# Combined query weights kept in DRAM, stored pair by pair and loaded from there in each step

### Which function is being tuned?

```python
x = x + layernorm(attn(layernorm(x)))        # x: 4 x 512 x 512, 32 heads
x = x + layernorm(ffn(layernorm(x)))         # ffn weights pass through a 16-level quantiser
# attn, low-rank:
q_c = h @ Wq_c.T + bq_c                      # 192 wide
q   = q_c @ Wq_up.T + bq_up                  # per head 128 (nope) + 64 (rope)
kv  = h @ Wkv_c.T + bkv_c                    # 64 (nope) + 64 (rope), shared by the heads
k   = [kv_nope @ Wk_up_head.T, kv_rope]
scores = q @ k.T / sqrt(192);  softmax;  times v;  sum of heads through Wo
```

### What does the change do?

`m_all` (64 KB of each partition) is replaced by a staging area `m_st` for two pairs (slot 0 and 1 in turn), and by `m_rows` in DRAM. SyncE stores each pair once its low part is written; `m_hi` of pair p waits until pair p - 2 has been stored; the steps load `m_now` from `m_rows`. All other SBUF tensors keep their addresses. ScalarE's loop over batches has its first pass written out.

```diff
@@ layout
-    kept = put(shared, [
-        ("m_all", [P, NH, 2, 2, P], F32R),
+    staged = put(shared, [("m_st", [P, 2, 2, 2, 2, P], F32R)])
+    kept = put(KEPT_AT, [                      # KEPT_AT = 90784
...
+        m_rows = nc.dram_tensor("m_rows", (P, NH, 2, 2, P), F32, kind="Internal").ap()
+        m_stored = [sem(f"m_stored{u}") for u in range(2)]
@@ SyncE
+            def store_m(b, i):
+                p = HP * b + i
+                sp.wait_ge(mh_split, p + 1)
+                sp.dma_start(m_rows[:, bass.ds(2 * p, 2), :, :, :],
+                             m["m_st"][:, i % 2, :, :, :, :].bitcast(F32)).then_inc(m_stored[i % 2], 16)
+
             def reload_heads(b, slots=range(HP)):
                 for i in slots:
-                    sp.wait_ge(mh_split, HP * b - HP + i + 1)
+                    store_m(b - 1, i)
                     load_heads(b, i)
@@ load_m
                 sp.dma_start(m["m_now"][:, u, :, :, :, :].bitcast(F32),
-                             m["m_all"][:, bass.ds(2 * g, 2), :, :, :].bitcast(F32)).then_inc(m_loaded[u], 16)
+                             m_rows[:, bass.ds(2 * g, 2), :, :, :]).then_inc(m_loaded[u], 16)
@@ SyncE, after the prelude's loads
             with sp.Fori(2, B) as b:
                 reload_heads(b)
-            sp.wait_ge(mh_split, PAIRS)
+            for i in range(HP):
+                store_m(B - 1, i)
+            for u in range(2):
+                sp.wait_ge(m_stored[u], 8 * PAIRS)
             sp.wait_ge(rope_bias, 1)
             load_m(0, 0, True)
@@ ScalarE, m_hi
                 act.wait_ge(mh_psum, p + 1)
-                dst = m["m_all"][:, bass.ds(2 * p, 2), :, :, :].rearrange("p h a k c -> p (h a) k c")
+                if not (isinstance(p, int) and p < 2):
+                    act.wait_ge(m_stored[u], 8 * (p - u))
+                dst = m["m_st"][:, u, :, :, :, :].rearrange("p h a k c -> p (h a) k c")
@@ ScalarE
-            with act.Fori(0, B - 1) as b:
+            prelude(0)
+            with act.Fori(1, B - 1) as b:
                 prelude(b)
```

More of the change, by code:

```diff
@@ L72 @@
 SBUF_AT, SBUF_END = 16512, 229344
+KEPT_AT = 90784
 def after(engine, semaphore, value):
@@ L126, in layout @@
     ])
+    assert staged <= KEPT_AT
     weights_at = put(shared, [
```

### What does the profiler show before the change?

The page is one execution under the profiler, slowest core; times in us unless marked ns, Lnnn a source line. Parts: engine busy times, 40 slices in busy tenths (PEclk is TensorE's granted clock), DMA queues, the critical chain, the costliest instruction groups (busy, mean ns, idle before and its releaser), DMA issues.

```text
span 1569.2 us, 30011 instructions
## 1 busy us (share of the span) xinstructions
PE 1535.6 (98%) x7604; PEld 1086.8 (69%) x7604; DVE 1229.9 (78%) x3035; ACT 870.7 (55%) x1930; POOL 490.4 (31%) x598
## 2 busy tenths in 40 slices
PE   7989999999999999999999999999979999999997
PEld 6866666666666666666666666666648888878886
DVE  6899999999999999999999999999974552444413
ACT  3456666666666766666667666666633432222211
POOL 0154444444444444444444444444410000000000
PEclk9999999999999999999999999999989999999999
DMA  7332222222223222222222222222423201010000
GB/s 231 94 105 66 94 64 78 82 64 86 73 66 93 64 77 83 64 86 74 67 92 64 80 80 64 90 70 67 123 70 83 81 20 42 1 53 0 27 1 27
DMA packets 107920, 111.52 MB, mean 71 GB/s; under 512 B 36720, under 2 KB 79856, under 8 KB 107888
## 3 DMA queue, kind: packets, MB, share of 16 engines
q1 hardware_dynamic: 107600, 110.32, 23.0%
q10 hardware_dynamic: 288, 0.79, 0.2%
HBM read 63.81 MB, written 13.63 MB: 49 GB/s over the span
## 4 chain that ended last, share of the span: by engine, by line
PE 96%; DVE 3%; ACT 1%; issue 0%; DMA 0%; DVEq 0%; SPq 0%; ACTq 0%
PE banks L371 17%; PE banks L373 16%; PE banks L372 16%; PE banks L470 15%; PE banks L456 15%; PE banks L479 3%; PE banks L448 2%; PE banks L445 2%; PE banks L449 2%; PE banks L447 2%; PE banks L446 2%; PE banks L392 1%; PE banks L501 1%; PE banks L491 1%; PE banks L382 1%
## 5 line engine op out<-in xcount | busy, mean ns | idle before, releaser
L842 POOL TENSOR_TENSOR w_neg<-below,w_neg 128x256 f32<-128x256 f32 x396 | 351.7, 888 | 320.6 <-DVE below L917 315.2
L745 ACT ACTIVATE prob<-banks,negmax 128x512 f32<-128x512 f32 x512 | 355.6, 695 | 170.4 <-DVE negmax L1153 167.5
L726 ACT ACTIVATE prob_t<-banks 128x512 f32<-128x512 f32 x512 | 307.3, 601 | 165.2 <-PE banks L456 152.8
L1153 DVE TENSOR_REDUCE negmax<-banks 128x1 f32<-128x512 f32 x512 | 348.4, 681 | 7.1 <-PE banks L373 1.7
L456 PEld LDWEIGHTS banks<-ident,prob 128*128 128x128 f32 x2048 | 249.3, 140 | 114.1 <-issue 53.2
L456 PE MATMUL banks<-ident,prob 128*128 128x128 f32 x2048 | 310.1, 274 | 2.1 <-ACT prob_t L726 2.0
L470 PE MATMUL banks<-prob_t,c_now 128*64 128x512 f32 x1024 | 247.7, 605 | 0.0
L371 PE MATMUL banks<-kv_lo,qe_hi 128*128 (+1 forms) x512 | 242.9, 474 | 2.9 <-DVE qe_lo L875 2.9
L373 PE MATMUL banks<-kv_hi,qe_hi 128*128 (+1 forms) x512 | 202.2, 395 | 0.0
L372 PE MATMUL banks<-kv_hi,qe_lo 128*128 (+1 forms) x512 | 200.9, 392 | 0.0
L921 DVE TENSOR_TENSOR w_pos<-w_pos,above 128x256 f32<-128x256 f32 x462 | 190.9, 413 | 2.3
(11 more groups left out here) (123 smaller groups left out, 2214.9 us busy)
## 6 DMA issues: line engine op xcount, KB each, us to landing
m_now<-m_all SPq DMA_DIRECT2D x64, 512.0 KB, 3.0
inv_sum<-inv_row SPq DMA_DIRECT2D x128, 128.0 KB, 3.0
w_in<-w_ffn_dram SPq DMA_DIRECT2D x66, 128.0 KB, 2.8
dq<-w_out SPq DMA_DIRECT2D x66, 128.0 KB, 2.6
c_now<-c_rows SPq DMA_DIRECT2D x64, 128.0 KB, 2.5
dq_in<-dq SPq DMA_DIRECT2D x22, 256.0 KB, 2.8
wn_in<-wq_nope_dram SPq DMA_DIRECT2D x16, 256.0 KB, 2.6
wv_now<-wv_upT_dram SPq DMA_DIRECT2D x64, 64.0 KB, 2.0
```

The lines of the kernel that those rows point to most:

```text
L726: act.activation(m["prob_t"][:, u, s, :, t * P:(t + 1) * P], bank(4 + tau % 2).rearrange("p (j q) -> p j q", j=TB), ACT.Copy).then_inc(pro ...
L745: act.activation(m["prob"][:, tau, :], bank(tau % 4), ACT.Exp, bias=m["negmax"][:, tau:tau + 1], accum_out=m["rowsum"][:, u, tau:tau + 1]) ...
L842: pool.tensor_tensor(m["w_neg"][:, :], m["below"][:, i, :], m["minus1"][:, :] if i == 0 else m["w_neg"][:, :], ALU.add).then_inc(pool_step, 1)
L1153: dve.tensor_reduce(m["negmax"][:, tau:tau + 1], bank(tau % 4), AX_X, ALU.max, negate=True).then_inc(max_done, 1)
```

### How long did it take before?

| | |
|---|---|
| time, median of 3 (lowest to highest) | 1577.96 us (1577.94 to 1578.53) |
| profiled execution: time, span | 1571.02 us, 1569.2 us |
| TensorE busy | 1535.6 us, 98% of the span; 96% of the chain of waits that ended last |
| VectorE, ScalarE, GpSimd busy | 78%, 55%, 31% |
| TensorE busy in 25 to 35 us / 88 to 1125 us | 10.00 of 10.00 us / 1032.85 of 1037.00 us |
| DMA rate in 9 to 25 us / 25 to 35 us | 230 GB/s / 288 GB/s |
| `m_now` <- `m_all`, 64 copies of 512 KB, issue to landing | 3.0 us |
| `c_rows` <- `c_nat`, 1 store of 512 KB to DRAM, issue to landing | 2.6 us |
| `x_all` <- x, 3 loads of 1 MB, issue to landing (min, median, max) | 5.3, 5.5, 7.8 us |

### What was expected?

TensorE was taken to bound the kernel, with the loss in the prelude before the steps. The terms 8 + 2 + 1 + 1 = 12 us gave a forecast of 1590 us, range 1584 to 1597 us.

### What happened to the run time?

The kernel now needs 0.96% more time.

| | before | after |
|---|---|---|
| time, median of 5 (lowest to highest), us | 1577.94 (1574.11 to 1578.53) | 1589.81 (1587.90 to 1596.04) |
| profiled execution, us | 1571.02 | 1596.04 |
| span of it, us | 1569.2 | 1594.2 |
| first query matmul in it, us | 86.88 | 111.05 |
| from there to the end, us | 1482.3 | 1483.2 |

The ratio is 1.0096, with a 95% interval of 1.0075 to 1.0118: slower by 0.75 to 1.2%. What the traces show is therefore where the time goes, and the medians are how much of it is typical.

The account below looks back on a forecast made before the run.

Parts of the forecast that it names:

- The steps neither gain nor lose: In the 64 steps, the load of `m_now` from DRAM, asked for a step early, should stay hidden: no gain, no loss.
- The first batch waits for the slot, behind x: 8 us of idle: In the prelude, pair 0's store queues behind x, `m_lo` of the fourth pair is 11 us late, TensorE idles 8 us.
- The first quantiser chunk holds VectorE: 2 us: In the prelude, the chunk is asked for after the late normalisation and holds VectorE about 2 us more.
- Later batches slip: 1 us: In later prelude batches, a 512 KB store needs about 3 us; VectorE slips about 1 us in each, one showing: 1 us.
- The first load of M is late: 1 us: Before the steps, the first `m_now` is issued at 84 us, landed at about 88, wanted at 86.88: 1 us.
- The clock was left out of the sum: A lower clock after the idle stretch, or slower DRAM stores, would push the time to 1597 us.

### Why the prediction held in time, and which terms of its sum did not

The main cause of the slowdown is where the new stores to DRAM stand in SyncE's order during the first 50 us: ScalarE waits for one that stands behind a load of x, and a load that VectorE needs waits behind others. The change took the kernel from 1577.9 to 1589.8 us (ratio 1.0096). With two parts undone, namely a place in SBUF for every pair, so that nothing waits for a store before the steps, and the first batch's four stores moved behind the loads that the second batch needs, it took 1575.9 us beside 1575.2 us for the kernel before (ratio 0.9994, interval 0.9970 to 1.0019), with every store to DRAM and every load from it still there. The first part alone, with the stores where the change puts them, left 1583.3 us beside 1574.7 us, ratio 1.0056. So about half of the loss goes with the wait for the slot (and what the clock does after it), and the other half, once that wait is gone, is the stores standing ahead of a load. The new order with the two slots kept was run in one form alone, the first two stores ahead of the second load of x and the third load of x behind the second batch's weights: ratio 1.0050, as the wait moved to the next batch.

- **The steps neither gain nor lose.** Right. They have 1038.85 and 1039.48 us of TensorE's work in 1043 us, although a load of M takes 3.3 us to land instead of 3.0. Letting the steps load from SBUF again while the stores stayed, with a place for every pair, did not bring the time back (ratio 1.0042, beside 1.0056 with the loads from DRAM).
- **The first batch waits for the slot, behind x: 8 us of idle.** The mechanism is right, the size low. The first store was put at landing at 31 us and the next at 34.5; they landed at 34.9 and about 37.4, and TensorE's idle was 11.62 us. Of the difference about 2.9 us is the late landing, and 1 us is that TensorE was done with its projection at 33.3 us instead of 34.3. The sum let 288 GB/s flow from 24.9 us on, where the trace has 85 and 122 GB/s from 24 to 26 and 26 to 28 us and over 300 from there to 36 us. The store issued at 25.68 us took 9.2 us where a lone store of 512 KB took 2.6. Putting the first two stores ahead of the second load of x let ScalarE's third write of a high part (`m_hi`) start at 21.1 instead of 34.9 us. In the Trainium skill, "DMA: Bandwidth & Descriptors", section "Queues, rings and completion order", each DMA engine consumes the descriptors of a ring in their order; the 9.2 us behind 1 MB of x agree with that.
- **The first quantiser chunk holds VectorE: 2 us.** In the changed kernel this term came to nothing, because the longer slot wait comes first: VectorE never waited for the chunk. The path is there, and came to light once the slot wait was taken away: VectorE waited 4.50 us for the chunk, TensorE was idle 4.03 us, and the kernel stayed 0.56% slow. It was priced as a load issued late; it is also a load queued behind 1 MB of stores.
- **Later batches slip: 1 us.** Mis-sized. In the second batch `m_hi` never waited for a store, since TensorE ran slowly; in the third it waited 1.60 and 2.93 us, and TensorE was idle 2.59 us. When the changed kernel was run again, TensorE was slow in part of the third batch and had no idle there.
- **The first load of M is late: 1 us.** Wrong. It was issued at 104.96 us, a load takes 3.3 us to land, and it was wanted at 111.05 us. Nor was it late where the last batch ran at full clock: with a place for every pair and the first stores moved it was issued at 87.01 and wanted at 91.16 us, and TensorE did not wait for it.
- **The clock was left out of the sum.** It was named only as a way to a longer time. In the profiled execution it is 10.1 us of the 24, in two stretches: at 0.53 of the full clock from 45 to 65 us, after 11.62 us of idle, and at 0.51 from 95 to 105 us. Nearly all of both is at 1.2 GHz. The Trainium skill, "TensorE: Matmul & The Clock Gate", section "HAM oscillation — how this bites in real kernels", tells of a wait for a DMA after which the next matmuls start at the lower clock; the first stretch agrees with that. Other falls here do not come from a wait: with the changed kernel run again the clock was 0.50 from 78 to 84 us after 11 us of unbroken work at full clock.

The sum of 12 us met the medians' 11.9 us in part by chance: 11.6 and 2.6 us of idle stood where 8, 2, 1 and 1 had been put. Measured a second time the change cost 16.9 us (1591.5 against 1574.7 us), and the two profiled executions lie 24 us apart in the prelude, with a mean clock of 0.993 in the one and 0.981 in the other. Both kernels vary with the mean granted clock: the one before from 1570.7 us at 0.993 to 1582.3 us at 0.984, the changed one from 1588.8 us at 0.987 to 1596.2 us at 0.979. The waits alone added 13.9 us of idle in the trace, about what the medians differ by (11.9 and 16.9 us). So in a typical run the clock adds little on balance; that is an estimate, since the changed kernel was traced only in executions of 1596.0 and 1596.2 us, and in the second of them TensorE idled less and was slow for longer. What the clock costs after the idle was not settled: filling the idle with 44 spare matmuls left the time at 1592.2 us, but the clock fell all the same some 6 us after they ended.

### What carries over to other kernels?

A DMA that a slot waits for is priced by what stands before it in its queue, and not by its median time to land: look at the bytes issued just ahead of it, and at which load now stands behind it. A buffer cut from 16 places to 2 makes its writer wait for a store; the first and least visible use of it, while inputs still arrive, is the one to work out. Removing one wait, or moving it, gains only up to the next one on the same chain: here each such step alone brought back about half. And a single trace is one execution: where the clock varies from one to the next, set the traced time beside the medians before a difference of two traces is read as the cost of a change.

### What did the runs show of the hardware?

- One store of 512 KB from SBUF to DRAM took 2.6 us by itself, a median of 3.1 us over the 16 of the changed kernel, and 9.2 us behind a 1 MB load.
- The granted clock can fall without idle in the records. When the changed kernel was run again, TensorE was busy in all of 66 to 77 us at 1.00 and in all of 78 to 84 us at 0.50. The kernel before had 0.51 from 60 to 63 us, busy throughout, with 0.23 us of idle at 51 us as its only wait of the prelude after the start.
- The clock column does not show a low clock at the start. In all eight traces the 512-column matmuls of the first projection took 0.63 us in the records, as in the slow stretches, and then 0.40 us, from 28.9 us on in the kernel before and from 26.35 us in the changed one, while the column reads 1.00 for both parts.
- Loads of 512 KB took 3.3 us from DRAM and 3.0 us from SBUF, 64 times each, without a difference in the steps.
